# First mixture: operands in PSUM, epsilon on GpSimd, five low parts a stage on VectorE, four unit banks, no engine loops

### What does this kernel compute?

```python
# mixture of layer 0: 64 experts of 64 features, all computed, weighted by cw; plus a shared one
h = silu(einsum('td,edf->etf', xf, W_up))
y = einsum('etf,efd->etd', h, W_down)
routed = einsum('etd,te->td', y, cw)
x = x + s * silu(shared + routed)
xn = layernorm(x)
# layer 1: gates, scan over the sequence, normalisation
f, i, o = sigmoid(...), sigmoid(...), sigmoid(...); z = tanh(...)     # of xn @ W.T + b
c = f_t * c + i_t * z_t
h = o_t * tanh(layer_norm(c))
# router of layer 1: top 2 of 8, rank of each token in its expert, capacity
logits = xn @ router_w.T
rank = cumsum(onehot, axis=0) - 1
```

### What does the change do?

- Four PSUM banks for the units, in place of three.
- Operands moved to PSUM: silu of the mixture's result (`gT`, now in the bank of `xnT`), the joined x (now in its own bank, from where statistics and normalisation read it; ScalarE copies it to `xnew` for the store), tanh of the f gate, i times z (in place, in the bank of z), `start_of`, and the second choice (computed once more, to PSUM).
- The two additions of epsilon go from VectorE to GpSimd.
- For units 4, 10, 16, 22 and 28 of a stage the multiply writes to the unit's own bank, ScalarE makes the high part from it, and VectorE subtracts, after the multiply of the next unit. GpSimd does nothing for these units.
- All engines have their passes written out.
- The banks of prodT, f and z are released by other events: the normalisation, the f gate's linear step, the scan.

```diff
-HBANKS = (3, 4)
+HBANKS = (4, 4)
-DVE_USES = ["prodT", "z", "rank", "cT", "nT"]
-ACT_USES = [u for u in USES[0] if u not in DVE_USES]
+DVE_USES = ["rank", "cT", "nT"]
+HELD = ["prodT", "f", "z"]
+ACT_USES = [u for u in USES[0] if u not in DVE_USES + HELD]
-ACT_AT = {"g": 3, "xnT": 13, "f": 15, ...
+ACT_AT = {"g": 3, "x1": 8, "xnT": 13, "f": 15, ...
+DVE_LOW = (4, 10, 16, 22, 28)
...
 def run_stages(eng, unit, follow, further=None):
-    if written_out:
-        for i in range(PASSES):
-            body(i)
-    else:
-        passes(eng, body)
+    for i in range(PASSES):
+        body(i)
...
 GpSimd, unit
+                if q in DVE_LOW:
+                    return
 GpSimd, follow ("rstd"; "crstd" alike)
+                        pool.wait_ge(ln_aggr, b.n("tiles", TILES))
+                        pool.tensor_scalar(vareps[:], mv[:, :, 1:2], LN_EPS, None, ALU.add).then_inc(ln_eps, 1)
 ScalarE
+                gated = hps[:, k % HBANKS[0], :] if q in DVE_LOW else hid[0:r0, k % r, :]
+                act.activation(hidh[0:r0, k % r, :], gated, ACT.Copy).then_inc(hi_done, 1)
-                        act.activation(gT[:], yps[:], ACT.Silu, scale=1.0 / YS).then_inc(g_done, 1)
+                        act.activation(bank(b, "xnT"), yps[:], ACT.Silu, scale=1.0 / YS).then_inc(g_done, 1)
+                    if name == "x1":
+                        act.wait_ge(ln_stats, b.n("tiles", TILES))
+                        act.activation(xnew[:].rearrange("p t d -> p (t d)"), bank(b, "prodT"), ACT.Copy).then_inc(x_kept, 1)
 TensorE, up
-                if not (s.first() and q < ring):
-                    pe.wait_ge(mul_done, s.n("unit", q - ring + 1))
+                if not (s.first() and q < HBANKS[n]):
+                    old = s.place(q) - HBANKS[n]
+                    if old % NQ[0] in DVE_LOW:
+                        pe.wait_ge(lo_done[1], low_count(old)[1])
+                    else:
+                        pe.wait_ge(mul_done, old + 1)
 TensorE, bank_free
+                if old in HELD:
+                    reader = {"prodT": (xn_ready, "tiles", TILES), "f": (gate_lin, "prep", 1), "z": (scan_done, "prep", 1)}
+                    pe.wait_ge(reader[old][0], b.n(reader[old][1], reader[old][2]))
 VectorE
+                if q - 1 in DVE_LOW:
+                    low_part(s, q - 1)
+            def low_part(s, q):
+                k = s.place(q)
+                dve.wait_ge(hi_done, s.n("unit", q + 1))
+                if k >= RING[0]:
+                    dve.wait_ge(dn_done, k - RING[0] + 1)
+                dve.tensor_tensor(hidl[:, k % RING[0], :], hps[:, k % HBANKS[0], :], hidh[:, k % RING[0], :],
+                                  ALU.subtract).then_inc(lo_done[1], 1)
-                        dve.tensor_tensor(prod[:], gT[:], sT[b.p][:], ALU.mult).then_inc(prod_done, 1)
+                        dve.tensor_tensor(prod[:], bank(b, "xnT"), sT[b.p][:], ALU.mult).then_inc(prod_done, 1)
-                        dve.tensor_scalar(vareps[:], mv[:, :, 1:2], LN_EPS, None, ALU.add).then_inc(ln_eps, 1)
+                        dve.wait_ge(x_kept, b.n("once", 1))
-                            dve.tensor_scalar(rec[b.p][:, t, 0:D], xnew[:, t, :], mv[:, t, 0:1], rstd[:, t, :],
+                            dve.tensor_scalar(rec[b.p][:, t, 0:D], bank(b, "prodT")[:, t * P:t * P + P], mv[:, t, 0:1], rstd[:, t, :],
-                        dve.tensor_scalar(gate_f[:], tg["f"][:], 0.5, 0.5, ALU.mult, ALU.add).then_inc(gate_lin, 1)
+                        dve.tensor_scalar(gate_f[:], bank(b, "f"), 0.5, 0.5, ALU.mult, ALU.add).then_inc(gate_lin, 1)
-                        dve.tensor_tensor_scan(cell[:], gate_f[:], iz[:], 0.0, ALU.mult, ALU.add
+                        dve.tensor_tensor_scan(cell[:], gate_f[:], bank(b, "z"), 0.0, ALU.mult, ALU.add
-                        dve.scalar_tensor_tensor(rec[b.p][:, :, D + E1:].bitcast(I32), chosen[1], float(NTOK),
+                        dve.scalar_tensor_tensor(rec[b.p][:, :, D + E1:].bitcast(I32), second, float(NTOK),
```

More of the change, by code:

```diff
@@ L1103 @@
          "nT": 29, "sR": 32}
-ACT_AT = {"g": 3, "xnT": 13, "f": 15, "i": 16, "z": 17, "o": 18, "share": 19, "nT": 29, "sR": 32}
+ACT_AT = {"g": 3, "x1": 8, "xnT": 13, "f": 15, "i": 16, "z": 17, "o": 18, "share": 19, "nT": 29, "sR": 32}
 DVE_AT = {"prod": 4, "xadd": 6, "stats": 7, "norm": 10, "top0": 15, "lin_f": 16, "top1": 18,
@@ L1154, in place @@
     def place(self, q):
-        return self.p * NQ[self.layer] + q
+        return (2 * self.i + self.p) * NQ[self.layer] + q
     def tiles(self):
@@ L1168, in steps_at, with low_count, run_stages @@
     return [k for k, v in table.items() if v == q]
-def run_stages(eng, unit, follow, written_out=False, further=None):
+DVE_LOW = (4, 10, 16, 22, 28)
+def low_count(u):
+    stage, q = divmod(u, NQ[0])
+    on_dve = stage * len(DVE_LOW) + sum(k <= q for k in DVE_LOW)
+    return (u + 1 - on_dve, on_dve)
+def run_stages(eng, unit, follow, further=None):
     def body(i):
@@ L1209, in mixture_phase @@
         hidh, hidl = sb("hidh", [P, RING[0], TOK], F16), sb("hidl", [P, RING[0], TOK], F16)
-        gT, prod = sb("gT", [P, TOK]), sb("prod", [P, TOK])
+        prod = sb("prod", [P, TOK])
         xnew = sb("xnew", [P, TILES, D])
@@ L1222, in mixture_phase @@
         xnT, srow = sb("xnT", [P, TOK]), sb("srow", [P, TILES, D])
-        tg = {g: sb("tanh_" + g, [P, TOK]) for g in "fio"}
+        tg = {g: sb("tanh_" + g, [P, TOK]) for g in "io"}
         gate_f = sb("gate_f", [P, TOK])
-        iz, cell, s1 = (sb(n, [P, TOK]) for n in ("iz", "cell", "s1"))
+        cell, s1 = (sb(n, [P, TOK]) for n in ("cell", "s1"))
         cn = sb("cn", [P, TILES, D])
@@ L1230, in mixture_phase @@
         over, place = sb("over", grid), sb("place", [P, K1, TILES])
-        start_of = sb("start_of", [P, K1, TILES])
         selh = sb("selh", grid, BF16)
@@ L1253, in mixture_phase @@
         ranked = cell_of(10 * E1, E1)
+        second = cell_of(6 * E1, E1)
+        start_of = mps[:, ROUTER, 14 * E1 * TILES:14 * E1 * TILES + K1 * TILES].rearrange("p (k t) -> p k t", k=K1)
         placed = mps[:, ROUTER, 12 * E1 * TILES:(12 + K1) * E1 * TILES].rearrange("p (k t e) -> p k t e", k=K1, t=TILES)
@@ L1260, in mixture_phase @@
         up_done, dn_done = sem("up_done"), sem("dn_done")
-        silu_done, mul_done, hi_done, lo_done = (sem(n + "_done") for n in ("silu", "mul", "hi", "lo"))
+        silu_done, mul_done, hi_done = (sem(n + "_done") for n in ("silu", "mul", "hi"))
+        lo_done = (sem("pool_lo_done"), sem("dve_lo_done"))
+        x_added, x_kept, f_done, iz_done = (sem(n) for n in ("x_added", "x_kept", "f_done", "iz_done"))
         g_done, prod_done, x_out = sem("g_done"), sem("prod_done"), sem("x_out")
@@ L1275, in mixture_phase @@
         W_LOADS = 5
-        TOPS = 6 + 5 + 1
+        TOPS = 6 + 5 + 2
         PLACING = 5
@@ L1335, in follow @@
                     load(nxt)
-                if q == 7:
-                    sp.wait_ge(dve_rel, b.n("dve_rel", 1))
-                    apart(sp)
+                if q == 9:
+                    sp.wait_ge(x_kept, b.n("once", 1))
                     out_t = scratch["x1"].rearrange("(n p) d -> p n d", p=P)
@@ L1352, in follow @@
                     sp.dma_start(out_t[:, b.tiles(), :], srow[:]).then_inc(s_out, 16)
-            run_stages(sp, unit, follow, written_out=True)
+            run_stages(sp, unit, follow)
             for q in range(NQ[0]):
@@ L1380, in unit @@
                 pool.tensor_tensor(hidl[0:r0, k % r, :], hid[0:r0, k % r, :], hidh[0:r0, k % r, :],
-                                   ALU.subtract).then_inc(lo_done, 1)
+                                   ALU.subtract).then_inc(lo_done[0], 1)
             def send(b, j):
@@ L1404, in follow @@
                     elif name == "crstd":
+                        pool.wait_ge(c_aggr, b.n("tiles", TILES))
+                        pool.tensor_scalar(cvareps[:], cmv[:, :, 1:2], 4 * LN_EPS, None, ALU.add).then_inc(c_eps, 1)
                         pool.wait_ge(c_eps, b.n("prep", 1))
@@ L1441, in follow @@
                         act.wait_ge(dn_done, b.n("unit", NQ[b.layer]))
+                        act.activation(bank(b, "xnT"), yps[:], ACT.Silu, scale=1.0 / YS).then_inc(g_done, 1)
+                        continue
+                    if name == "x1":
+                        act.wait_ge(ln_stats, b.n("tiles", TILES))
                         if not b.first():
-                            act.wait_ge(prod_done, b.n("once", 0))
-                        act.activation(gT[:], yps[:], ACT.Silu, scale=1.0 / YS).then_inc(g_done, 1)
+                            act.wait_ge(x_out, b.n("x_out", 0))
+                        act.activation(xnew[:].rearrange("p t d -> p (t d)"), bank(b, "prodT"), ACT.Copy).then_inc(x_kept, 1)
                         continue
@@ L1459, in follow @@
                         w = "fioz".index(name)
[L1460 to L1466, removed]
+                        if not b.first() and name == "i":
```

(49 more changed lines are left out.)

7 lines of the change are left out of this document (2 added, 5 removed).

### Where does the old version spend its time?

The page is one execution under the profiler, slowest core; times in us unless marked ns, Lnnn a source line. Parts: engine busy times, 40 slices in busy tenths (PEclk is TensorE's granted clock), DMA queues, the critical chain, the costliest instruction groups (busy, mean ns, idle before and its releaser), DMA issues. The chain is left out here.

```text
span 1242.6 us, 18713 instructions
## 1 busy us (share of the span) xinstructions
PE 1033.4 (83%) x5064; PEld 423.8 (34%) x5064; DVE 902.3 (73%) x1737; ACT 765.5 (62%) x1452; POOL 665.7 (54%) x658
## 2 busy tenths in 40 slices
PE   4689898989898999698888887888888852799965
PEld 3123332333333322133434343334333321455532
DVE  4698889898999998456777785777777753466643
ACT  1167676767676777576766665666666641577741
POOL 5422323333333222387696968786878662266663
PEclk9999999999999999799999998998999986899988
DMA  2453743314040403799885977786778521822215
GB/s 66 66 129 92 162 112 62 64 28 81 9 81 9 81 6 111 224 223 206 180 202 139 204 135 162 169 173 156 171 168 166 149 66 33 278 78 76 61 35 204
DMA packets 118642, 149.69 MB, mean 120 GB/s; under 512 B 18219, under 2 KB 72091, under 8 KB 118108
## 3 DMA queue, kind: packets, MB, share of 16 engines
q1 hardware_dynamic: 111740, 139.65, 48.9%
q0 software_dynamic: 6272, 8.94, 2.3%
q10 hardware_dynamic: 544, 0.13, 0.2%
HBM read 109.44 MB, written 40.04 MB: 120 GB/s over the span
## 5 line engine op out<-in xcount | busy, mean ns | idle before, releaser
L738 ACT ACTIVATE a_probs<-a_score 128x512 f32<-128x512 f32 x512 | 293.0, 597 | 128.3 <-PE a_score L819 121.6
L1380 POOL TENSOR_TENSOR m_hidl<-m_hid,m_hidh 128x512 f16<-128x512 f32 (+1 forms) x264 | 316.8, 1216 | 102.3 <-ACT m_hidh L1425 98.0
L916 DVE TENSOR_REDUCE a_mx<-a_mxps 128x2 f32<-128x1024 f32 x256 | 306.4, 1213 | 38.6 <-PE a_mxps L810 37.9
L1608 DVE TENSOR_TENSOR m_hid<-m_h,p_gates 128x512 f32<-128x512 f32 x256 | 172.6, 686 | 115.7 <-ACT m_h L1431 94.7
L1425 ACT ACTIVATE m_hidh<-m_hid 128x512 f16<-128x512 f32 (+1 forms) x264 | 163.9, 621 | 105.5 <-DVE m_hid L1608 105.3
L1431 ACT ACTIVATE m_h<-m_h 128x512 f32<-128x512 f32 (+1 forms) x264 | 153.1, 580 | 44.0 <-PE m_h L1519 36.6
L831 PE MATMUL a_ops<-a_probs,a_vst 128*32 128x512 f32 x1024 | 137.2, 608 | 0.8 <-ACT a_probs L738 0.8
L1899 POOL DMA_INDIRECT t_picked<-e_yrow,e_rows x88 | 87.0, 989 | 75.4 <-DVE e_yrow L2033 52.4
L1500 PE MATMUL m_y<-m_hidh,p_wdh 128*128 128x512 f16 (+1 forms) x264 | 101.9, 386 | 13.1 <-POOL m_hidl L1380 11.8
L819 PE MATMUL a_score<-a_qstack,a_kstack 128*128 128x512 f16 x256 | 97.3, 385 | 8.6 <-ACT a_probs L738 7.0
L819 PE MATMUL a_score<-p_gates,p_raw 128*128 128x512 f16 x256 | 98.6, 386 | 5.8 <-ACT a_probs L738 4.3
(11 more groups left out here) (223 smaller groups left out, 1837.1 us busy)
## 6 DMA issues: line engine op xcount, KB each, us to landing
p_gates<-t_cw SPq DMA_DIRECT2D x256, 256.0 KB, 5.6
t_slots<-p_blank SPq DMA_DIRECT2D x8, 723.9 KB
e_rows<-t_slots SPq DMA_DIRECT2D x8, 723.9 KB
t_qparts<-a_qparts SPq DMA_DIRECT2D x32, 128.0 KB
t_picked<-p_blank SPq DMA_DIRECT2D x8, 512.0 KB
p_raw<-up SPq DMA_DIRECT2D x8, 512.0 KB, 5.6
p_raw<-down SPq DMA_DIRECT2D x8, 512.0 KB, 5.9
p_gates<-t_picked SPq DMA_DIRECT2D x16, 256.0 KB, 4.1
```

Of the source, the lines that this page charges most:

```text
L738: act.activation(probs[:, kt % 2, g, :], score[:, g % 2, :], ACT.Exp, scale=SCALE / (QS * QS)).then_inc(exp_done, 1)
L916: dve.tensor_reduce(mx[ahead % 2][:, j // 2, g:g + 2], mxps[:, j % 2, :, :], AX.X, ALU.max).then_inc(mx_done, 1)
L1380: pool.tensor_tensor(hidl[0:r0, k % r, :], hid[0:r0, k % r, :], hidh[0:r0, k % r, :], ALU.subtract).then_inc(lo_done, 1)
L1608: dve.tensor_tensor(hid[:, k % r, :], hps[:, k % HBANKS[s.layer], :], gates[:, (q // UPC[s.layer]) % (SLOTS * GROUP), :], ALU.mult).then_i ...
```

### How long did it take before?

| what | value |
|---|---|
| median time | 1241.63 us |
| profiled execution: its own time, span | 1244.37 us, 1242.6 us |
| busy over the span: TensorE, VectorE, ScalarE, GpSimd | 1033.4, 902.3, 765.5, 665.7 us |
| busy in 760 to 820 us (60 us of the mixture): TensorE, VectorE, ScalarE, GpSimd | 50.85, 44.78, 40.45, 47.46 us |
| granted TensorE clock in that window, share of full | 0.95 |
| share of the DMA engines in that window | 0.72 |
| the gate multiply on VectorE (one operand in PSUM, 128x512) | 256 times, 686 ns |

### Did it help?

Change in run time: -3.2%.

The kernel after takes 1201.73 us (median of 8 runs, 1198.42 to 1204.14) against 1240.86 us before (8 runs on the same occasions): ratio 0.9682, 95% interval 0.9666 to 0.9697, or 39 us less. The profiled executions have spans of 1242.6 and 1197.2 us.

A forecast was written before the change was run, and what follows sets the result against it. TensorE was taken as the nearest limit, busy 50.9 of a 60 us window, idle while others lag. From 1241.6 us, 35 for seven stages and 5 for the loop gap gave about 1201; predicted 1200, 8 in 10 between 1176 and 1224.

The forecast's parts named there:

- about five of ten idle microseconds: TensorE in each of seven mixture stages with side work: about 5 us of ten idle go, 35 us in all.
- 5 for the loops: ScalarE's 5.8 us issue gap, taken for the loop's jump back: 5 us more to be gained.
- the sum for VectorE: VectorE's side work per stage: 9 us given back, low parts take 3.5 of it, net 5.5 us.
- 60.6 us a stage: Stage length in the first mixture, from the first seven stages taking 424.4 us.
- The operations of VectorE: VectorE, per stage: product 2.0 us less, four normalisations 2.1, scan about 1, f gate and slot arithmetic 1.5.
- taking the first epsilon from VectorE: VectorE's four-element addition, 2.33 us long: moving it gives VectorE back 2.3 us a stage.
- one more unit of slack: Fourth unit bank: gives TensorE one more unit of slack; no separate time was given.
- 3.5 us of load on VectorE against 6 off GpSimd: Five low parts a stage: about 0.69 us each on VectorE; GpSimd loses five subtractions of 1.22 us.
- The way to end slower: Held banks and ScalarE's in-order wait for statistics cost over 1.5 us a stage, ending near 1252 us; slower 0.06.
- the dependent steps of the stage: Normalisation, ranks and second normalisation in a mixture stage still hold TensorE, so the rest of its idle time stays.

### Why was the prediction right?

**The main cause.** VectorE's side work had all its operands in SBUF, and such an operation stretches or waits while GpSimd subtracts. In the kernel before the product took 0.69 us after the last unit, when GpSimd subtracts no more, and up to 3.34 us beside it. The change gives the product, the normalisations, the f gate and the scan an operand in PSUM, and their times become constant: product 682 ns, scan 1210 (2208 before). With only these operands back in SBUF, and all else of the change kept, the kernel took 1235.8 us against 1243.1 before; the whole change takes 1201.7. By the ratios to the kernel before (0.9933 against 0.9682) 31 of the 39 us hang on the operands' place. That is their worth as the last part to be added. Added right after the written out passes, with the epsilons on GpSimd and without the fourth bank and the low parts, they bring 21 us (1235.4 to 1214.4). The 31 can hold a few us that are not the operands': in that run TensorE still had to leave the f gate's bank alone until VectorE's step was done, as the change demands, and waited 4.7 us for it.

**The total.** The prediction was 1200 us, measured 1201.7. The forecast took 35 us out of TensorE's idle time, about five of ten idle microseconds in each of the seven stages with side work, and 5 for the loops. Against a kernel with nothing but its passes written out, these seven stages take 432.0 us and, with the whole change, 396.2: 35.8 less. TensorE's idle time in them fell from 9.8 to 5.2 us a stage. The mechanism and the size are right. By the medians the loops are worth 7 us and the rest 32, for a forecast of 5 and 35. But "about 5 of the ten" was not worked out from the terms, so its closeness is in part luck: one term of the sum for VectorE was worth nothing, and the pair of bank and low parts, for which it had no term in TensorE's time, was worth 13 us.

**The stages.** The forecast took 60.6 us a stage from the first seven of the eight. These hold the loop's gap of 5.8 us, and the first of them has no side work (48.3 us). Without the loops a stage with side work takes 61.7 us. The two errors in the size of a stage cancel nearly, and the forecast of 35 us does not suffer from them.

**The clock.** It was not in the sum. In 640 to 882 us it was 0.96 before, 0.99 with only the passes written out and 1.00 after, so most of what it gave came with the loops.

**The loops.** Forecast 5 us, measured 7 with the passes written out alone. The 5.8 us gap before a silu was the loop's jump back, as assumed; it is gone in that run. The first unit also starts 3 us earlier, of which 2 may have nothing to do with the loops (the other kernels with written out passes differ by as much).

**The operations of VectorE.** The product was forecast to lose 2.0 us a stage and lost 2.04 (2724 to 682 ns); four normalisations 2.1, lost 2.14; the scan "about 1", lost 1.0; the f gate and the slot arithmetic 1.5, lost 1.9. These hold. The other way round it was not foreseen that VectorE's operations also delay GpSimd's: its mean subtraction fell from 1217 to 1173 ns.

**The epsilon, mis-sized.** The prediction counted 2.3 us a stage for taking the first epsilon from VectorE. It was worth nothing. The 2.33 us were a wait for GpSimd's subtractions, and the next step, the power that makes one over the root of the variance on GpSimd, stands in the same queue: the wait before the normalisations grew from 7.4 to 21.6 us in the first seven stages. With the epsilons put back on VectorE the kernel took 1200.9 us, the same. An instruction stretched by another engine's queue did not make the kernel shorter when it moved into that queue.

**The bank and the low parts, right only together.** The prediction gave the fourth bank "one more unit of slack" and booked the low parts as 3.5 us of load on VectorE against 6 off GpSimd. Behind the other changes, the bank alone brought nothing (1215.4 us against 1214.4 without it), and the low parts with three banks cost 7 us (1221.4). Together they took 13 us off. The bank alone meets GpSimd's late low part, for which TensorE waits 27.7 us over the mixture (15.3 with both parts). The low part on VectorE alone holds a bank behind VectorE's wait for the power: 3.1 us of idle TensorE at one place of the stage, and the matmuls after it ran at 1.2 GHz (0.61 us in place of 0.38). Over the seven stages TensorE's idle time even fell (47.4 us, 50.0 without the low parts on VectorE); the loss was in its busy time, 8 us more.

**The way to end slower.** It was said that banks held until VectorE has read them, and ScalarE's wait for the statistics, could cost over 1.5 us a stage. Of the first kind, waiting for the f gate's step costs TensorE 2.2 us in all over the mixture (7.0 with the fourth bank and no low parts on VectorE), and ScalarE waits 3.7 us in all for the statistics, once; it did not come. It comes in another place when there are only three unit banks.

**The idle time that stays.** The prediction named the dependent steps of the stage. The second normalisation is one (12.8 us of TensorE's waits after), the ranks hold it for about 5. The largest wait, for GpSimd's low parts (15.3 us), it did not name.

### What carries over to other kernels?

Look at the spread of one instruction over its occurrences, not only at its mean: one that takes 0.69 us alone and up to 3.34 us beside another engine's work is not slow but contended, and moving one operand to PSUM can cure it without moving work. Moving a stretched instruction into the queue that stretched it gained nothing here. Buffers and the work that frees them belong together: a bank more and a subtraction moved were worth 13 us as a pair, and 0 and minus 7 us singly, so an experiment on one of two coupled parts says little about the pair. The order counts as well: the same operands were worth 21 us as an early part and 31 as the last.

### What was not expected of the hardware?

A four-element addition on VectorE waited up to 2.67 us for GpSimd and took 0.17 us alone. A linear step over 128x512 floats from SBUF took 427 ns alone, faster than the 680 ns from PSUM; it is the slower of the two only beside GpSimd, at 1.3 us. The contention goes both ways: beside the scan a subtraction on GpSimd took 1.89 us in place of 1.16. The jump back of a loop left ScalarE idle for 5.8 us. The Trainium skill, "Advanced Engine Details and Errata", section "Control Flow Timing", gives about 51 ns for a branch and 108 ns for a compare and branch; the gap here is over fifty times either, so it is not the branch itself, and what it is made of no run here shows.
